# A four-layer graph network: second weights of the third edge stage applied per edge, and PSUM operands for VectorE

### What is the reference?

```python
# third layer: an edge MLP, summed over the edges that end in a node
msg_in = jnp.concatenate([x[row], edge_attr], axis=-1)
h = msg_in @ W1 + b1                                     # 100000 edges, 256 features
h = jax.nn.gelu(_layernorm(h, g1, be1), approximate=False)
msg = h @ W2 + b2                                        # 256 -> 128 features
agg = jax.ops.segment_sum(msg, col, num_segments=x.shape[0])
u = jnp.concatenate([x, agg], axis=-1) @ Wu + bu
# last layer: a maximum over the edges that end in a node
msg = jnp.concatenate([x_i, x_j - x_i], axis=-1) @ W.T + b
out = jax.ops.segment_max(msg, dst, num_segments=x.shape[0])
```

### What was edited?

In the third edge stage (L2_edges) the activations of a batch are multiplied by the second weights (two float32 matmuls of 128x512, into a PSUM bank), and the scan then runs over 128 features in place of 256, with that bank as its source. Its stored rows have half the width, and the node stage after it has one transposed half and no folding of weights. The inverse roots of the layer norm are made for 8 batches at a time in place of 4, and their last step writes them to PSUM, from which the scaling of a batch reads them. There are 14 gather buffers in place of 10, and the pipeline is 16 batches deep in place of 11. In the last edge stage a row of source numbers is loaded to one partition, spread over the partitions by a matmul with ones into PSUM, and read from there by the one-hot comparisons.

```diff
+    out = rs if last is None or j < RS - 1 else last
+    return e.scalar_tensor_tensor(out=out, in0=a, scalar=1.5, in1=rs, op0=ALU.add, op1=ALU.mult)
...
-        H2 = dram("H2", (EP, 2 * P))
+        H2 = dram("H2", (EP, P))
...
 def L2_edges():
-            NR = 10
+            NR = 14
...
-            rst = [arena.get(C4) for _ in range(3)]
+            rst = [bank(7)[:, k * C8:(k + 1) * C8] for k in range(3)]
...
+            def pe_W(e, b):
+
+                e.wait_ge(r_.of(0), r_.at(b))
+                if b >= 2:
+                    e.wait_ge(scan.of(0), scan.at(b - 2))
+                for h in range(2):
+                    ins = e.matmul(bank(4 + b % 2), wA[:, h * P:(h + 1) * P], hT[b % 2][:, h, :], start=(h == 0),
+                                   stop=(h == 1))
+                ins.then_inc(W.of(0), 1)
...
             def pe(e):
                 meet(e)
-                for i in range(NBAT + 11):
-                    if 0 <= i - 9 < NBAT:
-                        pe_T(e, i - 9)
+                for i in range(NBAT + 16):
+                    if 0 <= i - 13 < NBAT:
+                        pe_T(e, i - 13)
                     if 0 <= i - 2 < NBAT:
                         pe_C(e, i - 2)
-                    if 0 <= i - 11 < NBAT:
-                        back_pe(e, i - 11, 2, psB, s2, scan, B, O_)
+                    if 0 <= i - 14 < NBAT:
+                        pe_W(e, i - 14)
+                    if 0 <= i - 16 < NBAT:
+                        back_pe(e, i - 16, 1, bank(6), s1, scan, B, O_)
...
-                        e.wait_ge(r_.of(0), r_.at(b))
+                        e.wait_ge(W.of(0), W.at(b))
                         if b >= 2:
                             e.wait_ge(B.of(0), B.at(b - 2))
-                        scan_dve(e, b, 2, [hT[b % 2][:, h, :] for h in range(2)], s2, kR, ld_k, scan, ALU.mult,
-                                 ALU.add, 0.0)
-                    if 0 <= i - 4 < NBAT and (i - 4) % 4 == 3:
-                        dve_rstd4(e, i - 4)
-                    if 0 <= i - 8 < NBAT:
-                        dve_D(e, i - 8)
+                        scan_dve(e, b, 1, [bank(4 + b % 2)], s1, kR, ld_k, scan, ALU.mult, ALU.add, 0.0)
+                    if 0 <= i - 4 < NBAT and ((i - 4) % 8 == 7 or i - 4 == NBAT - 1):
+                        dve_rstd8(e, i - 4)
+                    if 0 <= i - 12 < NBAT:
+                        dve_D(e, i - 12)
...
 def L2_nodes_L3_table():
-                    times(e, [(xT, wB[:, 0:P]), (aT, wM[0]), (bT, wM[1])], a, b).then_inc(n_U.of(0), 1)
+                    times(e, [(xT, wB[:, 0:P]), (aT, wB[:, P:2 * P])], a, b).then_inc(n_U.of(0), 1)
...
 def L3_edges():
+            sB = [bank(6 + k) for k in range(2)]
...
-                        e.dma_start(sR[j % 2], row(sF[b * CB * P:(b + 1) * CB * P], CB * P)).then_inc(ld_s.of(j), 16)
+                        e.dma_start(sR[j % 2][0:1, :], sF[b * CB * P:(b + 1) * CB * P].rearrange("(a n) -> a n", a=1)
+                                    ).then_inc(ld_s.of(j), 16)
...
+                        e.matmul(sB[j % 2], onesF[0:1, :], sR[j % 2][0:1, :], start=True, stop=True
+                                 ).then_inc(spread.of(0), 1)
...
-                    e.tensor_scalar(OH[j % 2][:, n, :], sR[j % 2], nodeid[:, n:n + 1], None, ALU.is_equal
+                    e.tensor_scalar(OH[j % 2][:, n, :], sB[j % 2], nodeid[:, n:n + 1], None, ALU.is_equal
                                     ).then_inc(oh.of(0), 1)
```

More of the change, by code:

```diff
@@ L167, in at_rows, with rsqrt_op @@
     return bass.IndirectOffsetOnAxis(ap=ap, axis=0)
-def rsqrt_op(e, j, v, rs, h, a):
+def rsqrt_op(e, j, v, rs, h, a, last=None):
     if j == 0:
@@ L180, in rsqrt_op @@
         return e.tensor_tensor(a, a, h, ALU.mult)
-    return e.scalar_tensor_tensor(out=rs, in0=a, scalar=1.5, in1=rs, op0=ALU.add, op1=ALU.mult)
+    out = rs if last is None or j < RS - 1 else last
+    return e.scalar_tensor_tensor(out=out, in0=a, scalar=1.5, in1=rs, op0=ALU.add, op1=ALU.mult)
 def build(nc, A, out):
@@ L1120, in fold_pe @@
                 e.matmul(B7, wt, u2, start=True, stop=True).then_inc(foldP.of(0), 1)
-            e.wait_ge(foldA.of(0), foldA.at(2 * len(w2) - 1))
+            if w2:
+                e.wait_ge(foldA.of(0), foldA.at(2 * len(w2) - 1))
             e.matmul(B7, ones_b2, u2, start=True, stop=True).then_inc(foldP.of(0), 1)
@@ L1483, in L1_nodes_L2_table @@
             Y = arena.get(NBLK, P)
-            ld_w, st_T = take("ldw", 8, 1, 16), take("stT", 1, 1, 16)
+            ld_w, st_T = take("ldw", 10, 1, 16), take("stT", 1, 1, 16)
             ends = Ends()
@@ L1494, in sp @@
                 e.dma_start(wD[:, :], row(A["L2_gnn_b1"], 2 * P)).then_inc(ld_w.of(0), 16)
+                e.dma_start(wA[:, 0:P], A["L2_gnn_W2"][0:P, :]).then_inc(ld_w.of(0), 16)
+                e.dma_start(wA[:, P:2 * P], A["L2_gnn_W2"][P:2 * P, :]).then_inc(ld_w.of(0), 16)
                 for k in range(4):
@@ L1524, in dve @@
                 e.tensor_scalar(Z, xn[:, :, :], small[:, 0, 0:1], None, ALU.mult).then_inc(own.sem, own.up())
-                e.wait_ge(ld_w.of(0), ld_w.at(7))
+                e.wait_ge(ld_w.of(0), ld_w.at(9))
                 center(e, W1ab[:, :], 2 * P, P, 0)
@@ L1574, in L2_edges @@
             hT = [arena.get(2, CB * P) for _ in range(2)]
-            s2 = [arena.get(2, CB * P) for _ in range(2)]
-            Ob = [arena.get(CB, 2 * P) for _ in range(3)]
+            s1 = [arena.get(1, CB * P) for _ in range(2)]
+            Ob = [arena.get(CB, P) for _ in range(3)]
             ja = arena.get(CB, 2 * P, dt=BF16)
-            var = [arena.get(C4) for _ in range(3)]
-            rst = [arena.get(C4) for _ in range(3)]
-            nh_, na_ = arena.get(C4), arena.get(C4)
+            C8 = 8 * CB
+            NQ8 = (NBAT + 7) // 8
+            var = [arena.get(C8) for _ in range(3)]
+            rst = [bank(7)[:, k * C8:(k + 1) * C8] for k in range(3)]
+            root, nh_, na_ = [arena.get(C8) for _ in range(3)]
             psC = PS[:, 0:1024]
-            psB = PS[:, 2048:3072]
             gs = take("gs", NBAT, NR, 16 * CB)
@@ L1586, in L2_edges @@
             so = take("so", NBAT, 3, 16)
-            C, t_, sq, D, T, r_, scan, B, O_ = [take(n, NBAT) for n in (
-                "C", "t", "sq", "D", "T", "r", "scan", "B", "O")]
-            rs = take("rs", NBAT // 4 * (RS + 1))
+            C, t_, sq, D, T, r_, W, scan, B, O_ = [take(n, NBAT) for n in (
+                "C", "t", "sq", "D", "T", "r", "V", "scan", "B", "O")]
+            rs = take("rs", NQ8 * (RS + 1))
             def sp(e):
                 meet(e)
-                for i in range(NBAT + 11):
+                for i in range(NBAT + 16):
                     if i < NBAT and i % 2 == 0:
                         g = i // 2
-                        rows_load(e, i, kR, keepR, ld_k, scan)
                         if g >= 3:
@@ L1599, in sp @@
                         e.dma_start(eT[g % 3], S32[:, g * GE:(g + 1) * GE]).then_inc(ld_e.of(g), 16)
-                    if 0 <= i - 11 < NBAT:
-                        back_sp(e, i - 11, H2, Ob, O_, so)
+                    if 0 <= i - 8 < NBAT and i % 2 == 0:
+                        rows_load(e, i - 8, kR, keepR, ld_k, scan)
+                    if 0 <= i - 16 < NBAT:
+                        back_sp(e, i - 16, H2, Ob, O_, so)
                 last_stores(e, so)
@@ L1640, in dve_t, with dve_rstd8 @@
                 e.tensor_tensor(t, t, psC, ALU.add).then_inc(t_.of(0), 1)
-            def dve_rstd4(e, b):
-                q = b // 4
-                v, r = var[q % 3], rst[q % 3]
+            def dve_rstd8(e, b):
+                q = b // 8
+                v = var[q % 3]
                 e.wait_ge(sq.of(0), sq.at(b))
@@ L1648, in dve_rstd4 @@
                     e.wait_ge(rs.of(0), rs.at(q * (RS + 1) + j))
-                    rsqrt_op(e, j, v, r, nh_, na_).then_inc(rs.of(0), 1)
+                    rsqrt_op(e, j, v, root, nh_, na_, rst[q % 3]).then_inc(rs.of(0), 1)
             def dve_D(e, b):
-                t, r = G[b % NR], rst[b // 4 % 3][:, b % 4 * CB:b % 4 * CB + CB]
-                e.wait_ge(rs.of(0), rs.at(b // 4 * (RS + 1) + RS))
+                t, r = G[b % NR], rst[b // 8 % 3][:, b % 8 * CB:b % 8 * CB + CB]
+                e.wait_ge(rs.of(0), rs.at(b // 8 * (RS + 1) + RS))
                 e.tensor_tensor(t, t, bf(r, 2 * P), ALU.mult).then_inc(D.of(0), 1)
@@ L1657, in dve @@
                 meet(e)
-                for i in range(NBAT + 10):
+                for v in var:
+                    ins = e.memset(v, 1.0)
+                ins.then_inc(own.sem, own.up())
+                e.wait_ge(own.sem, own.n)
+                for i in range(NBAT + 16):
                     if 0 <= i - 3 < NBAT:
                         dve_t(e, i - 3)
-                    b = i - 10
+                    b = i - 15
                     if 0 <= b < NBAT:
-                        e.wait_ge(r_.of(0), r_.at(b))
```

(61 more changed lines are left out.)

### Where does the old version spend its time?

The page is one execution under the profiler, slowest core; times in us unless marked ns, Lnnn a source line. Parts: engine busy times, 40 slices in busy tenths (PEclk is TensorE's granted clock), DMA queues, the critical chain, the costliest instruction groups (busy, mean ns, idle before and its releaser), DMA issues.

```text
span 6338.6 us, 75318 instructions
## 1 busy us (share of the span) xinstructions
PE 3862.7 (61%) x20312; PEld 3072.2 (48%) x20312; DVE 4193.2 (66%) x10938; ACT 2931.2 (46%) x10983; POOL 4693.1 (74%) x3931
## 2 busy tenths in 40 slices
PE   1876667767776777742333333366666663888884
PEld 1666556656665666632333333255555553444443
DVE  3867666766676777655444444488888885666664
ACT  0766666666666666641222222266666663111111
POOL 3688888888888888873777777477778772777775
PEclk7877777887788778775555555588887786999997
DMA  6766766666767766653666666377777772555553
GB/s 172 187 158 160 164 162 164 156 161 158 163 163 165 165 157 158 159 106 82 169 170 169 171 167 162 107 224 218 225 223 219 220 209 68 140 148 144 148 147 100
DMA packets 911779, 1031.01 MB, mean 163 GB/s; under 512 B 105156, under 2 KB 722794, under 8 KB 910826
## 3 DMA queue, kind: packets, MB, share of 16 engines
q1 hardware_dynamic: 672698, 661.46, 35.2%
q0 software_dynamic: 238640, 364.57, 28.5%
HBM read 666.52 MB, written 359.11 MB: 162 GB/s over the span
## 4 chain that ended last, share of the span: by engine, by line
POOL 63%; issue 21%; DVE 6%; DMA 6%; PE 4%; SPq 0%; POOLq 0%; ACT 0%; DVEq 0%; ACTq 0%
POOL arena L1348 22%; POOL tab L1056 17%; POOL arena L1074 12%; POOL arena L1942 10%; DMA arena<-T,srcI 2%; DMA tab<-arena 2%; POOL arena L1096 2%; DVE arena L1336 1%; PE PS L299 1%; PE PS L1876 1%; DVE arena L1654 1%; PE PS L1610 1%; PE PS L293 0%; DVE arena L565 0%; DVE arena L1640 0%
## 5 line engine op out<-in xcount | busy, mean ns | idle before, releaser
L1348 POOL DMA_INDIRECT arena<-T,srcI x1568 | 1676.5, 1069 | 615.5 <-issue 471.4
L1056 POOL DMA_INDIRECT tab<-arena x784 | 1327.2, 1693 | 252.0 <-issue 216.7
L1074 POOL DMA_INDIRECT arena<-T,srcI x784 | 852.0, 1087 | 275.1 <-issue 248.0
L1318 ACT ACTIVATE arena<-PS 128x512 f32<-128x512 f32 (+1 forms) x588 | 434.3, 739 | 1322.6 <-PE PS L1310 1320.3
L1942 POOL DMA_INDIRECT arena<-T,srcI x656 | 688.0, 1049 | 282.4 <-issue 196.2
L773 PE MATMUL PS<-We,arena 65*128 65x256 f32 x1568 | 610.4, 478 | 366.0 <-DVE arena L815 289.9
L1336 DVE TENSOR_TENSOR_SCAN arena<-arena,PS 128x512 f32<-128x512 bf16 x392 | 500.6, 1277 | 489.3 <-PE PS L1893 180.6
L1412 PE MATMUL PS<-ident,arena 128*128 128x128 f32 x784 | 218.6, 434 | 655.6 <-DVE arena L1421 655.6
L1310 PE MATMUL PS<-ident,arena 128*128 128x128 f32 x3136 | 586.8, 334 | 4.9 <-ACT arena L1318 4.4
L773 PEld LDWEIGHTS PS<-We,arena 65*128 65x128 f32 x1568 | 363.7, 244 | 454.8 <-issue 393.7
L775 PE MATMUL PS<-arena 128*128 128x256 f32 x1568 | 581.1, 458 | 0.0
(11 more groups left out here) (272 smaller groups left out, 9774.1 us busy)
## 6 DMA issues: line engine op xcount, KB each, us to landing
H<-arena SPq DMA_DIRECT2D x588, 256.0 KB, 2.3
H<-arena SPq DMA_DIRECT2D x196, 512.0 KB, 3.9
arena<-keepR SPq DMA_DIRECT2D x294, 256.0 KB, 5.6
arena<-sF SPq DMA_DIRECT2D x98, 512.0 KB, 6.2
arena<-wF SPq DMA_DIRECT2D x98, 512.0 KB, 7.5
arena<-dF SPq DMA_DIRECT2D x98, 512.0 KB, 8.7
arena<-T,srcI POOLq DMA_INDIRECT x3008, 3.8
arena<-in_ea64T SPq DMA_DIRECT2D x98, 256.0 KB, 4.8
```

The source lines that it names most:

```text
L1056: e.indirect_dma_start(out=tabs[k % KT], out_offset=at_rows(iA[b % 10][:, c:c + 1]), in_=X2[b % 3][:, c, :], in_offset=None, compute_op=AL ...
L1074: e.indirect_dma_start(out=Gs[b % NR][:, c, :], out_offset=None, in_=T0, in_offset=at_rows(srcI[:, CB * b + c:CB * b + c + 1])).then_inc(g ...
L1318: e.activation(flat(Ob[b % 3]), psB, ACT.Copy).then_inc(O_.of(0), 1)
L1348: e.indirect_dma_start(out=dst[:, c, :], out_offset=None, in_=T_tab, in_offset=at_rows(srcI[:, CB * b + c:CB * b + c + 1])).then_inc(gs.of ...
```

### How fast was the old version?

| what | value |
|---|---|
| median of three runs | 6336.16 us (6331.51 to 6345.62) |
| the profiled execution, its own time | 6340.36 us |
| its span | 6338.6 us |
| third edge stage, about | from 4060 to 5230 us |
| last edge stage, about | from 5380 to 6270 us |
| POOL (GpSimd) busy in the span | 4693.1 us (74%) |
| DVE (VectorE) | 4193.2 us (66%) |
| PE (TensorE) | 3862.7 us (61%) |
| share of POOL in the chain that ended last | 63%, with 21% "issue" |

### What was predicted before the run?

The prediction took GpSimd's gather issue to bound both changed edge stages. From 6336 us it took 170 for the third stage and 45 for the last, giving 6121, stated as 6120 us, range 6065 to 6200 us.

### Faster or slower?

The kernel now needs 3.8% less time.

The changed kernel takes 6095.51 us (median of 8 runs, 6092.04 to 6100.66), against 6335.36 us for the kernel before (8 runs, 6316.61 to 6345.62): a ratio of 0.9623, with a 95% interval of 0.9611 to 0.9635. The profiled executions have spans of 6105.6 and 6338.6 us, 233.0 us apart.

What follows compares the result with a forecast made beforehand.

Steps and rivals of the forecast that it cites:

- I expect the new scan, and the scaling with its PSUM operand, to leave the gathers alone: Third edge stage: with PSUM operands gathers are not stretched, and a batch falls from 5.94 to 5.0 to 5.1 us.
- about one of four, 0.9 us a batch: Third edge stage: gathers starting while the scan reads SBUF take 1.84 us, against 0.94 undisturbed.
- 170: Third edge stage: microseconds expected off, 196 batches at 0.87 us each.
- VectorE's load is beside the point as time: Third edge stage: VectorE matters only as a disturbance to gathers; GpSimd's gather issue bounds the stage.
- 30 to 60 us: Last edge stage: 656 gathers give this back, falling from 1.347 to 1.25 to 1.30 us each.
- The node stage and the drain before it: Node stage shorter by some 15 us, taken back by five batches of extra pipeline depth when the third stage drains.
- TensorE's sizes: Third edge stage: two matmuls add about 1.3 us a batch, four dropped transposes save 0.66; 4.2 rises to 4.9.
- The rival: Third edge stage: half-clock TensorE bounds it at some 7.5 us a batch, adding 310 us: 6600 us; chance of slower 0.05.
- The sum, 6121: Whole kernel: 6336 - 170 (third edge stage) - 45 (last edge stage) = 6121 us.

### Why was the prediction right, and where it was off?

The main cause is that gathers are no longer held. GpSimd issues one gather after the other and bounded both edge stages in the kernel before. A gather that starts while VectorE runs an instruction reading two operands from SBUF ends only some 0.8 us after that instruction; one that starts beside a comparison reading its row from SBUF is held for less, 1.25 us in all in one case. With the operand or row in PSUM a gather takes 0.945 us: in the third stage it had taken 1.181, in the last 1.042. The stretch of time in which gathers are issued became 175.1 us shorter in the third stage and 63.9 us in the last; the kernel lost 239.8 us.

- That the hold comes from where VectorE's operand lies was right, and shown. In the changed kernel the inverse roots alone (the small operand of the scaling), put back to SBUF, cost 90.5 us; the scan's source alone, copied to SBUF, cost 63.5 us; the row of the last stage alone, copied to SBUF, cost 69.9 us and brought that stage's gathers back to 886.9 us, so the row's place is all of that stage's gain.
- "I expect the new scan, and the scaling with its PSUM operand, to leave the gathers alone": right, a batch fell from 5.94 to 5.0 us. I had put the loss on the scan, "about one of four, 0.9 us a batch". In the kernel before it did lie there: of what gathers took above 0.95 us from 4300 to 5100 us, 116.0 us were beside scans and 9.7 beside the scaling. But this does not say what taking the scan away gives. With only the scan's source moved to PSUM, at full width, the kernel before got 23 us faster, not 170: a gather that passes the scan is caught by the scaling behind it, and 106.0 us were then lost beside the scaling. With only the roots moved it got 54 us faster. The gain needs both.
- "VectorE's load is beside the point as time" was wrong as soon as the holds were gone, and that the sum came out all the same is in part luck. With both operands moved and the scan still 256 wide, VectorE was busy for 95% of the stage and gathers waited for buffers; the stretch became 106.5 us shorter. The other 68.6 of the 175.1 us need the rest of the change, to which the prediction gave no part of the gain. VectorE's busy share fell to 76% (580.76 of 760 us) in the changed kernel: its scans take 195.2 / 153 = 1.28 us a batch in place of 344.8 / 141 = 2.45, and the small instructions of the inverse roots, made for 8 batches at a time, 0.34 us in place of 0.58. That speaks for the width. The 14 buffers in place of 10, the deeper pipeline and the roots' grouping were not tried apart, so how the 68.6 us divide stays open.
- The last stage: "30 to 60 us", taken as 45, was too small; it gave 63.9. Every gather went back to its undisturbed time, 1.248 us with its gap, the low end of the 1.25 to 1.30 us that I gave. I had not reckoned that the comparisons would become longer (0.736 against 0.480 us). From 5230 to 5950 us VectorE and TensorE are now each busy for 93%, so little is left to find behind this gain.
- The node stage and the drain before it (from the third stage's last gather to the node stage's first), which I let cancel at 15 us each, measured -11.7 and +9.6 us.
- TensorE's sizes were off both ways. The rival was that TensorE at half its clock bounds the third stage, at 7.5 us a batch (6600 us in all). I had 4.2 us a batch before and 4.9 after. In the kernel before, 567.91 us for 603 / 4 batches are 3.77 us; after, 642.03 us for 152 batches are 4.22. The two added float32 matmuls were too small in the sum: 2.01 us a batch, not the 1.3 that I had worked out from float32 transposes of as many columns. What TensorE did before was too large, and the work that stayed fell from some 3.1 us a batch (3.77 less 0.66 for the transposes dropped) to 2.2. The granted clock, a mean over the levels of 1.2 and 2.4 GHz, was 0.95 in that stage, where TensorE was busy for 84%, and had been 0.81, where it was busy for 63%; that can account for a part. The feared half clock did not come about.

The sum, 6121, is 25 us above the measured time; 19 of them are the size of the last stage's gain, and 5 that of the third's.

Two sentences of the Trainium skill bear on this. Its page "SBUF — State Buffer", section "Who interferes with whom", says that a VectorE instruction with two SBUF inputs contends with a GpSimd instruction that reads SBUF, that one in a mode that uses both ports for one tensor contends with GpSimd too, both through an exclusive shared port pair, and that one with at most one SBUF input outside such modes does not; the runs agree, 1.80 us for a gather beside the scaling from SBUF against 0.95 beside the one with a PSUM operand. Its page "VectorE: DVE Perf Modes", section "Why PSUM operands drop a tier", says that the two-port mode needs both SBUF read ports, so that a float32 source in PSUM falls to the base rate; the comparisons' 0.736 against 0.480 us agree in direction.

### What carries over to other kernels?

Where GpSimd's DMA issue sets the pace, look in the timeline for gathers that take longer than the rest, and see which VectorE instruction runs beside each; putting one operand of it in PSUM frees the issue, and a tile of 32 columns, the scaling's small factor, was enough for 90.5 us here. Free all such instructions of the loop, not the one that is seen to hold: the others catch what it lets pass (23 us with the scan alone, 54 with the scaling alone, 78 with both, before the scan was made narrower). Then see what bounds next: with both freed VectorE was busy for 95%, and a comparison from PSUM takes 0.736 us in place of 0.480.

### What did the runs show of the hardware that was not expected?

- A held gather ends at a fixed time after the instruction that holds it: 0.74 to 0.77 us after a scan and 0.80 to 0.83 after a scaling, in the changed kernel with the one or the other reading from SBUF. It can get through even if another instruction of the same kind comes at once: in the kernel before, a gather that started at 4810.65 beside a pair of scans ended at 4812.49, while the pair, 2.45 us from 4810.47, ended at 4812.92.
- The start decides whether a gather is held. With the scan's source copied back to SBUF in the changed kernel (scans of 1.28 us, 4300 to 5060 us), all 96 gathers that started from 0.1 to 1.0 us into a scan were held, and none of the 14 that started sooner.
- A scan of 128x512 takes 1.27 us, and a scaling of 128x1024 1.20 us, whether the operand is in SBUF or in PSUM; a comparison of 128x512 to bfloat16 takes 0.480 us from SBUF and 0.736 from PSUM.
- A float32 matmul of 128x512 shows as two records and takes 306.1 / 304 = 1.01 us in the changed kernel's third stage; four float32 transposes of 128x128, as many columns, are one record each and take 4 x 92.8 / 608 = 0.61 us.
- In the third stage TensorE's granted clock was 0.81 in the kernel before, where TensorE was busy for 63%, and 0.95 in the changed kernel, where it was busy for 84%.
